# Three TensorE turnings of a language-model block moved to other places in the instruction order

**Profile.** How to read it: one execution, slowest core, us unless ns; L and a number is a source line. 1 busy time by engine, 2 the same in 40 slices (tenths; PEclk the granted TensorE clock), 3 DMA queues, 4 the chain that set the end, 5 groups by cost and what they waited for, 6 DMA issues and landing times.

```text
span 383.8 us, 8643 instructions
## 1 busy us (share of the span) xinstructions
PE 375.2 (98%) x3311; PEld 343.4 (89%) x3311; DVE 286.2 (75%) x579; ACT 194.4 (51%) x376; POOL 83.9 (22%) x134
## 2 busy tenths in 40 slices
PE   8999999999999999999999999999999999999996
PEld 5687888999989999899999999899998999899995
DVE  5878856899558974789558995589747896488674
ACT  4568466636436455445456364365555464563210
POOL 5601220003600063002800036000630014001223
PEclk9999999999999999999999999999999999999999
DMA  6700020000110021000210001100210000100011
GB/s 209 214 8 2 2 58 0 2 2 15 45 56 0 2 53 62 2 2 2 56 56 2 2 14 44 56 0 2 57 56 2 2 0 2 56 0 3 0 56 56
DMA packets 8273, 12.04 MB, mean 31 GB/s; under 512 B 1050, under 2 KB 6960, under 8 KB 8240
## 3 DMA queue, kind: packets, MB, share of 16 engines
q1 hardware_dynamic: 6288, 5.94, 4.6%
q0 software_dynamic: 1536, 4.33, 4.1%
q10 hardware_dynamic: 416, 1.28, 1.0%
HBM read 7.36 MB, written 4.19 MB: 30 GB/s over the span
## 4 chain that ended last, share of the span: by engine, by line
PE 89%; ACT 4%; DVE 3%; DMA 1%; issue 1%; POOL 0%; ACTq 0%; DVEq 0%; POOLq 0%
PE ps L402 83%; PE ps L474 3%; PE ps L437 2%; DMA wts<-in_wqkv 1%; ACT k_group L820 1%; DVE wts L1122 1%; ACT q_group L820 1%; ACT wo_hi L820 0%; ACT st_hi L820 0%; DVE st L1023 0%; ACT y_hi L820 0%; PE ps L442 0%; DVE y_lo L1059 0%; ACT at_hi L820 0%; POOL emb L328 0%
## 5 line engine op out<-in xcount | busy, mean ns | idle before, releaser
L1122 DVE TENSOR_TENSOR wts<-ps,cst 128x512 f32<-128x512 f32 x128 | 86.1, 687 | 22.6 <-PE ps L402 21.2
L402 PE MATMUL ps<-wo_hi,at_hi 128*128 128x256 f32 x256 | 73.5, 287 | 0.0
L402 PE MATMUL ps<-wo_lo,at_hi 128*128 128x256 f32 x256 | 72.2, 282 | 0.0
L402 PE MATMUL ps<-wo_hi,at_lo 128*128 128x256 f32 x256 | 71.9, 281 | 0.0
L354 POOL TENSOR_TENSOR ln_ve<-ln_mv,cst 128x2 f32<-128x2 f32 (+1 forms) x33 | 6.6, 199 | 281.8 <-DVE ln_mv L1052 262.0
L402 PE MATMUL ps<-wqkv_hi,y_hi 128*128 128x352 f32 x192 | 64.9, 338 | 0.8 <-DVE y_lo L1059 0.8
L402 PE MATMUL ps<-wqkv_lo,y_hi 128*128 128x352 f32 x192 | 61.9, 322 | 0.0
L402 PE MATMUL ps<-wqkv_hi,y_lo 128*128 128x352 f32 x192 | 61.8, 322 | 0.0
L402 PE MATMUL ps<-wts,V 128*64 128x128 f32 x1024 | 60.4, 275 | 0.0
L402 PEld LDWEIGHTS ps<-wts,V 128*64 128x64 f32 x1024 | 55.5, 137 | 2.9 <-issue 0.2
L820 ACT ACTIVATE at_hi<-ps 128x512 fp32r<-128x512 f32 x64 | 38.1, 598 | 39.2 <-PE ps L402 39.2
(11 more groups left out here) (96 smaller groups left out, 614.3 us busy)
## 6 DMA issues: line engine op xcount, KB each, us to landing
out_h<-outb SPq DMA_DIRECT2D x7, 512.0 KB, 2.8
wts<-in_wqkv ACTq DMA_DIRECT2D x1, 1056.0 KB, 5.5
outb<-in_wo SPq DMA_DIRECT2D x1, 1024.0 KB, 8.3
emb<-in_table,idx_cur POOLq DMA_INDIRECT x28, 2.8
raw_ff<-in_wff SPq DMA_DIRECT2D x1, 256.0 KB, 3.0
out_h<-outb SPq DMA_DIRECT2D x1, 256.0 KB, 2.1
out_h<-outb SPq DMA_DIRECT2D x2, 128.0 KB, 1.7
cst<-in_consts ACTq DMA_DIRECT2D x1, 198.5 KB, 2.8
```

What stands on the lines that cost most here:

```text
L402: return nc.tensor.matmul(*args, skip_group_check=True, **kw)
L1122: tt(wts[:, c % 2, g * HG:(g + 1) * HG, :], scores_ps(b, n), causal.unsqueeze(1).to_broadcast([P, HG, P]), ALU.mult).then_inc(s_wts, 1)
```

**Old kernel.**

| what | value |
|---|---|
| measured time, median of 3 runs | 385.89 us (385.86 to 386.14) |
| the profiled execution: time; span | 385.68 us; 383.8 us |
| TensorE matmul (PE) | 375.2 us busy, 98% |
| VectorE (DVE) | 286.2 us busy, 75% |
| ScalarE (ACT) | 194.4 us busy, 51% |
| granted TensorE clock | full in all 40 slices |
| chain that ended last | PE 89%, ACT 4%, DVE 3% |
| mask, L1122, x128 | mean 687 ns |
| lo part of heads, L1146, x64 | mean 681 ns |

**Reference program.**

```python
h = W[x] + einsum('dr,rbs->bsd', lora_B, lora_A[:, x]) * 2
y = layernorm(h)
q, k, V = y @ W_Q, y @ W_K, y @ W_V                  # one number per head for q and k, 64 for V
q, k = tanh(q) * pi/4, tanh(k) * pi/4
heads = cos(q) * cumsum(cos(k) * V) + sin(q) * cumsum(sin(k) * V)
denom = cos(q) * cumsum(cos(k)) + sin(q) * cumsum(sin(k)) + 1e-6
h = h + einsum('deh,bthe->btd', W_O, heads / denom)
h = h + layernorm(h) @ (W + up_aux @ lora_up @ lora_down @ down_aux).T + b
```

**Change tried.** On TensorE, in `rows_by_two`, the turning of the next h's first pair of chunks goes from ahead of the last score product of chunk 1 to behind the cross products of chunks 0 and 1; that of the second pair goes from between score products of chunk 2 to behind the attend products of chunk 1. In every batch but the last, the turning of a_rep goes behind the last `qkv` and the first step of `out_proj` (or `qkv`), ahead of `k_sums`. ScalarE copies its hi part after the features, and VectorE makes its stack after the copies of k. No operation is added or dropped.

```diff
--- before.py
+++ after.py
@@ -707,20 +707,20 @@
                     weights(b, n // G, n % G)
                     if n < 6:
                         out_proj(prev, STEPS[5] + 2 * n, STEPS[5] + 2 * n + 2)
-                do_turn_y(0, nxt, 0)
                 weights(b, 1, G - 1)
                 for c in range(0, C, 2):
                     for x in (c, c + 1):
                         for half in range(2):
                             cross(b, x, half)
+                    if c == 0:
+                        do_turn_y(0, nxt, 0)
                     for x in (c, c + 1):
                         for g in range(G):
                             attend(b, x, g)
                     if c == 0:
+                        do_turn_y(0, nxt, 1)
                         for i in range(2 * G):
                             weights(b, 2 + i // G, i % G)
-                            if i == 1:
-                                do_turn_y(0, nxt, 1)
                             if i == 4:
                                 do_turn_y(1, prev, 0)
                             if i == 6:
@@ -748,11 +748,11 @@
                     qkv(b, N_THIRDS - 3)
                     misc_read.append((s_out, added(b + -2, 2)))
                     qkv(b, N_THIRDS - 2)
+                if not first:
+                    qkv(b, N_THIRDS - 1)
+                step(0)
                 if not last:
                     do_turn_a(nxt)
-                if not first:
-                    qkv(b, N_THIRDS - 1)
-                step(0)
                 k_sums(b)
                 turn_k(b)
                 if not first:
@@ -939,12 +939,12 @@
                 if not first:
                     v_copy(b, N_THIRDS - 3)
                     v_copy(b, N_THIRDS - 2)
-                if not last:
-                    hi_of_turned(misc[:, 0:P], (s_atp, done(nxt, 1, 1)), s_ahi, None)
                 if not first:
                     v_copy(b, N_THIRDS - 1)
                 features(b)
                 left(0)
+                if not last:
+                    hi_of_turned(misc[:, 0:P], (s_atp, done(nxt, 1, 1)), s_ahi, None)
                 hi_of_turned(kt_ps, (s_ktp, done(b, 1, 1)), s_khi, (s_ast, done(nxt if not last else b, 1, 1)))
                 left(1)
                 hi_of_turned(qt_ps, (s_qtp, done(b, 1, 1)), s_qhi, (s_kmix, done(b, 1, 1)))
@@ -1241,8 +1241,9 @@
 
                 if not last:
                     a_copies(nxt)
+                k_copies(b)
+                if not last:
                     a_to_stack(nxt)
-                k_copies(b)
                 q_over_den(b)
                 k_to_mix(b, first)
                 if first:
```

More of the change, by code:

```diff
@@ L750, in run @@
                     qkv(b, N_THIRDS - 2)
-                if not last:
-                    do_turn_a(nxt)
                 if not first:
@@ L755, in run @@
                 step(0)
+                if not last:
+                    do_turn_a(nxt)
                 k_sums(b)
```

**Effect.** Slower: a run takes 0.79% more time than it did.

| | before | after |
|---|---|---|
| median of 4 runs | 385.88 us | 389.04 us (388.9 to 389.11) |
| ratio of after to before | | 1.0079, 95% interval 1.0066 to 1.0092 |
| profiled execution: time; span | 385.68; 383.8 us | 388.9; 387.0 us |
| TensorE matmul busy | 375.2 us, 98% | 378.3 us, 98% |
| VectorE busy | 286.2 us | 285.7 us |

What follows compares the result with a forecast made beforehand. The prediction took TensorE, busy 98% of the span, as the bound. It summed 385.9 us before, plus 4.4 us lost in six steady batches, minus 0.5 us gained, to 389.8 us, range 387.2 to 391.3.

Steps and rivals of the forecast that it cites:

- What is lost at once: Before the attend products: the moved turning no longer hides the mask wait and comes on top, some 0.3 to 0.4 us.
- the end of the cross products: Chunk 1 on TensorE: despite the turning's move they still end near 170.95 us; the turning, about 0.44 us net, follows.
- the late y_lo: On VectorE: y_hi ends near 172.2, VectorE stands about 1.05 us, the next row's first mask moves from 175.22 to 176.25.
- 0.44 us won back: Second score product of chunk 2, moved from 175.98 to 177.0: second turning no longer follows, leaving about 0.55 us lost.
- The small gains: Around a_rep's turning: neighbours delayed about 0.12 us either way, features some 0.07 us earlier, seven times, 0.5 us at most.
- the changes of operand type: At the seams by the moved turnings on TensorE: fewer changes may bring 0.1 us per batch.
- the 0.15 us on each of two later steps of chunk 2: Next two steps: VectorE work of 0.69 + 0.68 us against TensorE's 1.19 us, about 0.15 us more each.

**Why the prediction was right, and where its shares were off.**

**The direction and the size.** The prediction said 389.8 us (387.2 to 391.3), slower, because the first turning of h filled a wait. Measured were 389.04 us. The main cause is shown: the first turning of h used to stand between two score products, in time in which TensorE would otherwise wait for VectorE's masks of the scores; moved behind the cross products, it leaves that wait open and then adds its own time. With all of the change but this one move the kernel took 385.58 us, against 389.04 us with it: 3.46 us (3.66 us if each is set against the kernel before as measured beside it). With the turning between the two halves of the cross product, ahead of the half that waits for a mask, it took 386.08 us.

**What is lost at once.** The prediction put 0.3 to 0.4 us per batch ahead of the attend products; it is 0.50 us (7.26 to 7.76 us behind the first score product). The length of the turning itself was right: it adds 0.43 us between cross and attend products, where 0.44 us were forecast. The term that was mis-sized is the end of the cross products. The prediction let them end 0.1 us earlier once the turning ahead of them was gone; they ended 0.07 us later. In before, the second cross half already started 0.06 us after the mask that it waits for (170.54 to 170.60), so there was no 0.1 us to win. The 0.07 us come from slightly longer steps between the score products, which no run explains (last section).

**What comes through VectorE.** ScalarE copies the turned tile out (y_hi), and VectorE then subtracts that copy to get the remainder (y_lo). The prediction called the late y_lo "worse": VectorE, which works in order, would stand about 1.05 us for y_hi. It stood 1.07 us, and the first mask of chunk 2 moved from 11.44 us (175.22 - 163.78) to 12.50 us (176.96 - 164.46) behind the batch's first score product, as forecast. But as a cause this step was over-weighted: it was given some 0.2 us per batch at the second score product of chunk 2 and up to 0.3 us behind it. With the subtraction moved behind VectorE's next two additions, the stand was gone and the kernel took 388.20 us: this path is worth 0.84 us, 0.14 us per batch. The turning's own time, no longer hidden in the wait of the cross products, is 6 x 0.43 = 2.6 us.

**What the second turning does.** The prediction took its time as the same at both places, 0.44 us won back where it used to follow the second score product of chunk 2. That holds where the first turning keeps its old place. With the first turning moved alone the kernel took 391.72 us, 2.7 us more than with the whole change, of which the part on a_rep, worth 0.7 us when it was moved alone, explains a quarter. In its trace TensorE waited for the first mask of chunk 2 and did the second turning after it. In the whole change the second turning is done in that wait. With the first turning at its old place, the second one's move and the part on a_rep together gave 385.58 us against 386.08 us for the kernel before (ratio 0.994 to 1.0004).

**The small gains.** The prediction allowed 0.5 us for the turning of a_rep, seven times 0.07 us by which the features might come earlier. Measured with this part alone: 0.71 us, 385.98 to 385.27 us (ratio 0.9967 to 1.0003). About 0.35 us of it comes once, in batch 1, where TensorE had stood for a_rep: it did the turning 0.46 us after the product ahead of it, at a pace of 0.16 us. This wait stood in the profile of before, and the prediction had passed over it. The stretches between the stages are shorter by 0.04 to 0.08 us each in the whole change (142.29 to 163.78 before and 143.01 to 164.46 after is the shortest gain), near the forecast 0.07 us; that it is the features that come earlier was not tested. The 0.1 us per batch that the prediction thought possible at the changes of operand type, and left out of its sum, no run shows.

**The sum.** Over the six batches the stages from first to last score product lose 4.0 us (0.62 to 0.70 us each), the stretches between them give back 0.3 us, and start and batch 1 give back 0.5 us: 3.2 us, the difference of the two spans. The forecast had 4.4 us lost and 0.5 us gained, where it was 4.0 us and 0.8 us. Its own working, 0.55 to 0.85 us in each of six batches, has its middle at 4.2 us; for the 4.4 us it gives no reason. Of the 0.70 us in the batch shown, 0.50 us come at once where about 0.35 us were forecast, and 0.20 us behind it where up to 0.5 us were: two mis-sized terms that offset each other, so that the mechanism was right but the closeness of the total is in part luck. One of them is the 0.15 us on each of two later steps of chunk 2 in which VectorE sets the pace, where about 0.1 us came together.

**What to carry to other kernels.**

Before an instruction is moved, compare its length with the wait of the instruction behind it: here 0.44 us of turning covered a wait for masks, and placing it behind that wait instead of ahead of it cost 3 us, on an engine that reads as 98% busy before and after. Read starts and the waits of the weight loads, not busy shares. And undo parts both alone and out of the whole: the first turning's move cost 5.7 us alone and 3.5 us beside the others, because the second one's move filled a wait that the first had opened.

**What was not expected of the hardware.**

- A product that waits for a mask starts about 0.05 us after the mask ends: in after the first mask of chunk 2 ends at 176.96 + 0.68 = 177.64 and the second score product of chunk 2 starts at 177.69; with the first turning moved alone they are 178.83 + 0.68 = 179.51 and 179.56. Its weight load starts together with it, at 177.69 and at 179.56, and the product's record is 0.50 us long, against 0.39 us for the score products that did not wait. The Trainium skill (TensorE: Matmul & The Clock Gate, section Step-by-step: what each phase is for) says that weight loads are pulled ahead of running products while the products keep program order. The traces agree as far as they go: the weight load of the last but one score product of chunk 1 starts at 170.05 in after while its product starts at 170.17, but the loads that waited for a mask started no earlier than it allowed.
- From the first to the seventh score product of chunks 0 and 1 there are 5.64 us in before (163.78 to 169.42) and 5.71 us in after (164.46 to 170.17), with the same instructions between them and a granted clock of 1.00. It makes up 0.07 us of the batch's 0.50 us. It is not tied to the change: in after, batch 1 has the 5.64 us too, and with the part on a_rep alone some batches have the one and some the other. What causes it stays open.
